# Routing two of four batches inside the last pass of the stage before, with counts in bfloat16

## What was changed

The routing code becomes functions that both stages call. Two sets of the same steps run for batches 0 and 1 inside the last head pass, hung on steps of its order (`first_rows` on TensorE, ScalarE and VectorE); batch 0's scatters are issued by GpSimd there, batch 1's at the begin of the expert stage, which then routes batches 2 and 3 only. The logits' small loads are issued before the loop of the heads. The one-hot tile, its sums, the ones and the triangle are bfloat16 (they are fp32 before), so the counting matmuls are too. The rows of batches 0 and 1 are laid over tiles that the last pass no longer reads (its weights, angles, TM and R), which now form one tensor.

```diff
+def count_ranks(nc, pe, s, r, b, i, bank):
+    pe.wait_ge(s["hot"], i + 1)
+    OH, to = r["OH"], bank[:, 0:NT * E3]
+    nc.tensor.matmul(to, r["trib"][:, :], OH[:, i, :, :].rearrange("p t e -> p (t e)"), start=True, stop=False)
+    for other in range(b):
+        nc.tensor.matmul(to.rearrange("p (t e) -> p t e", e=E3), r["ones"][:, :],
+                         r["RS"][:, other, None, :].broadcast_to([128, NT, E3]), start=False, stop=False)
+    for t in range(NT - 1):
+        last = nc.tensor.matmul(to[:, (t + 1) * E3:].rearrange("p (t e) -> p t e", e=E3), r["ones"][:, :],
+                                OH[:, i, t, None, :].broadcast_to([128, NT - 1 - t, E3]), start=False, stop=t == NT - 2)
+    last.then_inc(s["ranked"], 1)
...
+def send_rows(nc, pool, s, r, b, i, XA, slots, scattered):
+    pool.wait_ge(s["beside"], i + 1)
+    pool.wait_ge(s["slot_ready"], i + 1)
+    for t in range(NT):
+        nc.gpsimd.indirect_dma_start(out=slots, out_offset=bass.IndirectOffsetOnAxis(ap=r["SC"][:, b * NT + t:b * NT + t + 1], axis=0),
+                                     in_=XA[:, t, :], in_offset=None).then_inc(scattered, 16)
...
 # stage_ffn3, GpSimd
-                for b in range(B):
-                    pool.wait_ge(s["beside"], b + 1)
-                    pool.wait_ge(s["slot_ready"], b + 1)
-                    for t in range(b * NT, (b + 1) * NT):
-                        nc.gpsimd.indirect_dma_start(...)
+                for t in range(NT, 2 * NT):
+                    nc.gpsimd.indirect_dma_start(out=slots, ..., in_=early[1][:, t - NT, :], in_offset=None).then_inc(scattered, 16)
+                for i in range(2):
+                    send_rows(nc, pool, s, r, 2 + i, i, XAs[i], slots, scattered)
...
 # stage_ffn3, TensorE
-                turn_batch(0)
-                pe.wait_ge(s["ld"], 96)
-                pe.wait_ge(s["one"], 1)
-                logits(0)
-                turn_batch(1)
-                ranks(0)
-                logits(1)
-                turn_batch(2)
-                logits(2)
-                turn_batch(3)
-                ranks(1)
-                logits(3)
-                ranks(2)
-                ranks(3)
+                turn_batch(nc, pe, s, 2, 0, XAs[0], P[0:2], ident)
+                gate_logits(nc, pe, s, r, 0, XC[:, 0, :], P[2])
+                turn_batch(nc, pe, s, 3, 1, XAs[1], P[0:2], ident, used, (0,))
+                count_ranks(nc, pe, s, r, 2, 0, P[6])
+                turn_batch(nc, pe, s, 3, 1, XAs[1], P[0:2], ident, used, (1,))
+                gate_logits(nc, pe, s, r, 1, XC[:, 1, :], P[3])
+                count_ranks(nc, pe, s, r, 3, 1, P[7])
...
 # stage_heads, GpSimd, last pass
                         elif what == "ysum":
                             branch_sum(args[0], q, at)
+                            if isinstance(q, int) and args[0] == 4:
+                                pool.wait_ge(emptied, 16)
+                                send_rows(nc, pool, e, r, 0, 0, early[0], slots, scattered)
...
 # stage_heads, TensorE, last pass
+                    if key == ("score", 18, 3):
+                        turn_batch(nc, pe, e, 0, 0, early[0], both_banks, ident)
+                    elif key == ("score", 19, 2):
+                        pe.wait_ge(e["ld"], 96)
+                        gate_logits(nc, pe, e, r, 0, turned_rows, P[1])
+                    elif key == ("score", 21, 0):
+                        pe.wait_ge(e["one"], 2)
+                        count_ranks(nc, pe, e, r, 0, 0, P[2])
+                    elif key == ("score", 21, 3):
+                        turn_batch(nc, pe, e, 1, 1, early[1], both_banks, ident, freed)
+                    elif key == ("score", 22, 3):
+                        gate_logits(nc, pe, e, r, 1, turned_rows, P[1])
+                    elif key == ("value", 24, 24):
+                        count_ranks(nc, pe, e, r, 1, 1, P[2])
...
 # stage_heads, ScalarE, last pass
+                    if key == ("score", 17, 3):
+                        root_of(nc, act, e, r, 0, slice(0, 2 * NT))
+                    elif key == ("score", 19, 0):
+                        keep_turned(nc, act, e, 0, turned_rows, both_banks)
+                    elif key == ("score", 19, 3):
+                        keep_beside(nc, e, T, 0, early[0])
+                    elif key == ("score", 20, 3):
+                        gate_exponentials(nc, act, e, r, 0)
+                    elif key == ("score", 22, 1):
+                        keep_turned(nc, act, e, 1, turned_rows, both_banks)
+                        keep_beside(nc, e, T, 1, early[1])
+                    elif key == ("score", 24, 0):
+                        gate_exponentials(nc, act, e, r, 1)
...
 # stage_heads, VectorE, last pass
+                    if key == ("join", 7):
+                        row_moments(nc, r, T, 0, 0)
+                        row_moments(nc, r, T, 1, 1).then_inc(e["stat"], 1)
+                        row_statistics(nc, dve, e, r, 0, slice(0, 2 * NT))
+                        row_inverse(nc, dve, e, r, 0, slice(0, 2 * NT))
+                        row_norm(nc, e, r, T, 0, 0, early[0])
+                    elif key == ("norm", 4):
+                        row_norm(nc, e, r, T, 1, 1, early[1])
+                        dve.wait_ge(e["ld"], 96)
+                        shift_logits(nc, dve, link, e, r, 0, 0, P[1])
+                        choose_expert(nc, dve, link, e, r, 0, 0)
+                        place_rows(nc, dve, link, e, r, 0, 0, early[0], P[2])
+                    elif key == ("project", 4):
+                        shift_logits(nc, dve, link, e, r, 1, 1, P[1])
+                        choose_expert(nc, dve, link, e, r, 1, 1)
+                        place_rows(nc, dve, link, e, r, 1, 1, early[1], P[2])
```

More of the change, by code:

```diff
@@ L1 @@
 import itertools
+import math
 import numpy as np
@@ L1128, with route_tiles @@
 IDS, PROB = 2 * C, 2 * C + 1
-def stage_ffn3(nc, keep, PS, P, T, ident, upto_tri, d, slots, out):
+ROUTE_SEMS = ("stat", "var", "std", "inv", "normed", "beside", "xt_ready", "xc_ready", "lg_ready", "shifted", "exp", "sub", "hot",
+              "ranked", "slot_ready")
+def route_tiles(sb, spare):
+    parts, at = {}, 0
+    for name, shape in (("LG", [2, NT, E3]), ("A1", [2, NT, E3]), ("A2", [2, NT, E3]), ("st", [2 * NT, 6]), ("tmp", [4, 2 * NT]),
+                        ("RX", [7, 2 * NT]), ("va", [2 * NT]), ("mean", [2 * NT]), ("deviation", [2 * NT]), ("inverse", [2 * NT])):
+        size = math.prod(shape)
+        part = spare[:, at:at + size]
+        if len(shape) == 2:
+            part = part.rearrange("p (a c) -> p a c", a=shape[0])
+        elif len(shape) == 3:
+            part = part.rearrange("p (a t c) -> p a t c", a=shape[0], t=shape[1])
+        parts[name] = part
+        at += size
+    return {**parts, "gw": sb("gw", [C, E3]), "gb": sb("gb", [128, E3]), "ecol": sb("ecol", [128, E3]), "eslot": sb("eslot", [128, E3]),
+            "OH": sb("OH", [128, 2, NT, E3], BF16), "RS": sb("RS", [128, B, E3], BF16),
+            "ones": sb("ones", [128, 128], BF16), "trib": sb("trib", [128, 128], BF16), "SC": sb("SC", [128, TT], U32),
+            "tok": sb("tok", [128, TT]), "row_of": sb("row_of", [128, TT], U32)}
@@ new lines, in route_loads, with of_batch, turn_batch @@
+def route_loads(r, d):
+    return ((r["gw"][:, :], d["gate_w"]), (r["gb"][:, :], d["gate_b"].broadcast_to([128, E3])),
+            (r["ecol"][:, :], d["ecol"].broadcast_to([128, E3])), (r["eslot"][:, :], d["eslot"].broadcast_to([128, E3])),
+            (r["tok"][:, :], d["tok"]), (r["row_of"][:, :], d["row_of"]))
+def of_batch(b, halves=(0, 1)):
+    return slice(b * NT + 4 * halves[0], b * NT + 4 * halves[-1] + 4)
+def turn_batch(nc, pe, s, b, i, XA, banks, ident, free=None, halves=(0, 1)):
+    for h in halves:
+        pe.wait_ge(s["normed"], i * 2 + h + 1)
+        if i:
+            pe.wait_ge(s[free[h]], i * 2 - 1 + h if free[h] == "xc_ready" else i)
+        for t in range(4):
+            last = nc.tensor.transpose(banks[h][:, t * 128:(t + 1) * 128], XA[:, 4 * h + t, 0:C], ident[:, :])
+        last.then_inc(s["xt_ready"], 1)
@@ new lines, in gate_logits @@
+def gate_logits(nc, pe, s, r, i, XT, bank):
+    pe.wait_ge(s["xc_ready"], i * 2 + 2)
+    for t in range(NT):
+        last = nc.tensor.matmul(bank[:, t * E3:(t + 1) * E3], XT[:, t * 128:(t + 1) * 128], r["gw"][:, :], start=True, stop=True)
+    last.then_inc(s["lg_ready"], 1)
+def count_ranks(nc, pe, s, r, b, i, bank):
[9 more added lines that the diff above has]
+    last.then_inc(s["ranked"], 1)
@@ new lines, in root_of, with keep_beside, keep_turned @@
+def root_of(nc, act, s, r, h, half):
+    act.wait_ge(s["var"], h + 1)
+    nc.scalar.activation(r["deviation"][:, half], r["va"][:, half], ACT.Sqrt).then_inc(s["std"], 1)
+def keep_beside(nc, s, T, b, XA):
+    nc.scalar.activation(XA[:, :, C:2 * C], T[:, of_batch(b), :], ACT.Copy).then_inc(s["beside"], 1)
+def keep_turned(nc, act, s, i, XT, banks, other=False):
+    for h in range(2):
```

(105 more changed lines are left out.)

168 lines of the change are left out of this document (61 added, 107 removed).

## What the kernel has to compute

```python
t = t + _L3_attn_ref(_ln_t(t), ...)      # 4 groups of 4 heads; their sum goes through Wproj
t = t + _L3_ffn_ref(_ln_t(t), ...)

def _L3_ffn_ref(h, gate_w, gate_b, w1, b1, w2, b2):
    x = h.reshape(T, D)                                   # all 4 batches in one row: T = 4096
    probs = softmax(x @ gate_w + gate_b)
    idx = argmax(probs); prb = probs[idx]
    one_hot = jax.nn.one_hot(idx, E)
    pos = (cumsum(one_hot, axis=0) * one_hot).sum(-1) - 1 # a token's rank in its expert, over all batches
    kept = pos < C                                        # C = 640 slots for each of 8 experts
    buf = zeros((E, C, D)).at[idx, pos_safe].set(x, mode='drop')
    hmid = relu(einsum('ecd,edf->ecf', buf, w1) + b1)
    ybuf = einsum('ecf,efd->ecd', hmid, w2) + b2
    y_tok = ybuf[idx, pos_g] * (prb * kept)
    ...
```

## Baseline

| | |
|---|---|
| median of 3 runs | 2594.59 us (2593.18 to 2597.1) |
| the profiled execution | 2595.74 us |
| its span in the trace | 2593.5 us |
| TensorE busy | 2346.2 us, 90% |
| VectorE busy | 1814.3 us, 70% |
| ScalarE busy | 1410.9 us, 54% |
| GpSimd busy | 1261.7 us, 49% |
| TensorE, VectorE, ScalarE, GpSimd busy from 2380 to 2400 us | 17.99, 3.88, 11.55, 7.71 us |
| the same from 2400 to 2420 us | 14.81, 3.75, 4.14, 1.26 us |
| the same from 2420 to 2440 us | 15.36, 17.98, 7.54, 0.20 us |
| the same from 2460 to 2490 us | 6.86, 5.97, 0.00, 20.19 us |

### Profiler output for the unedited kernel

One profiled execution on the slowest core, in us unless ns is written; L12 is line 12 of the kernel. 1 busy time (PEld: TensorE's weight loads), 2 busy tenths in 40 slices (PEclk: granted clock), 3 DMA queues, 4 the chain that ended last, 5 costly groups with the idle time before them and its releaser, 6 DMA issues. The chain is left out here.

```text
span 2593.5 us, 51536 instructions
## 1 busy us (share of the span) xinstructions
PE 2346.2 (90%) x16829; PEld 1701.4 (66%) x16829; DVE 1814.3 (70%) x3640; ACT 1410.9 (54%) x2487; POOL 1261.7 (49%) x966
## 2 busy tenths in 40 slices
PE   6889978766999999999999999999999999999866
PEld 4666655554676767767676676766766776675655
DVE  5868757875768677686777768677686767766536
ACT  2135544433576665666666575665666656575223
POOL 1106671001374664846557375664746657373245
PEclk8999998878999999999999999999999999999778
DMA  3040300112411112111220212112111220210233
GB/s 121 1 104 10 90 11 16 63 38 57 142 38 41 41 39 55 24 47 37 46 59 16 55 37 45 44 32 55 30 41 37 46 58 16 55 21 17 79 116 101
DMA packets 82188, 128.13 MB, mean 49 GB/s; under 512 B 15824, under 2 KB 58240, under 8 KB 81728
## 3 DMA queue, kind: packets, MB, share of 16 engines
q1 hardware_dynamic: 77616, 119.47, 18.4%
q0 software_dynamic: 3024, 7.43, 0.9%
q10 hardware_dynamic: 1472, 0.24, 0.1%
HBM read 61.26 MB, written 20.79 MB: 32 GB/s over the span
## 5 line engine op out<-in xcount | busy, mean ns | idle before, releaser
L2671 ACT ACTIVATE a_PT<-PS 128x512 f32<-128x512 f32 (+1 forms) x1104 | 584.2, 565 | 365.3 <-PE PS L2527 244.1
L2381 POOL TENSOR_TENSOR a_KT<-a_PT 128x256 f32<-128x256 f32 (+2 forms) x175 | 349.5, 2008 | 457.9 <-ACT a_PT L2671 449.4
L2740 DVE TENSOR_REDUCE a_NM<-PS 128x2 fp32r<-128x512 f32 (+2 forms) x512 | 290.8, 612 | 131.8 <-PE PS L2471 72.7
L2381 POOL TENSOR_TENSOR a_KT<-a_KT,a_PT 128x1024 f32<-128x1024 f32 (+1 forms) x122 | 370.9, 3040 | 8.5
L2521 PE MATMUL PS<-a_QH,a_K 128*128 128x512 f32 (+3 forms) x768 | 292.0, 390 | 1.1 <-ACT a_PT L2671 1.0
L2752 DVE TENSOR_REDUCE a_MX<-PS 128x1 f32<-128x512 f32 (+3 forms) x432 | 265.9, 665 | 32.5 <-PE PS L2486 18.0
L2521 PE MATMUL PS<-a_QH,a_KSW 128*128 128x192 f32 (+3 forms) x832 | 264.6, 339 | 12.1 <-DVE a_NM L2740 10.5
L2486 PE MATMUL PS<-a_K,a_QH 128*128 128x512 f32 (+3 forms) x768 | 252.4, 404 | 9.3 <-DVE a_K L2727 7.9
L2522 PE MATMUL PS<-a_QL,a_K1B 76*128 76x512 f32 (+3 forms) x768 | 259.4, 348 | 0.0
L2471 PE MATMUL PS<-a_KSW,a_QH 128*128 128x256 f32 (+2 forms) x1024 | 196.8, 304 | 4.1 <-DVE a_QL L2724 4.1
L2471 PEld LDWEIGHTS PS<-a_KSW,a_QH 128*128 128x128 f32 x1024 | 162.4, 192 | 49.2 <-DVE a_NM L2740 19.4
(11 more groups left out here) (436 smaller groups left out, 5193.7 us busy)
## 6 DMA issues: line engine op xcount, KB each, us to landing
a_KWB<-a_KSW SPq DMA_DIRECT2D x64, 256.0 KB, 3.3
a_K1B<-a_K SPq DMA_DIRECT2D x32, 512.0 KB, 4.8
a_XC<-latents SPq DMA_DIRECT2D x16, 512.0 KB, 3.8
a_CKS<-latents SPq DMA_DIRECT2D x16, 512.0 KB, 4.6
a_CF<-latents SPq DMA_DIRECT2D x16, 448.0 KB, 4.1
slots<-in_empty_slots SPq DMA_DIRECT2D x1, 5160.0 KB, 19.8
f_XB<-slots SPq DMA_DIRECT2D x8, 645.0 KB, 5.7
c_EX<-in_experts SPq DMA_DIRECT2D x1, 4608.0 KB, 17.9
```

The source lines that it names most:

```text
L2381: nc.gpsimd.tensor_tensor(total, one_in, other_in, ALU.add).then_inc(s["added"], 1)
L2671: nc.scalar.activation(PT[:, to:to + width], turning(key)[:, 0:width], ACT.Exp).then_inc(s["taken"], 1)
L2740: nc.vector.tensor_reduce(NM[:, i, DH:].rearrange("p (h x) -> p h x", x=3)[:, h:h + 2, x], ring(key)[:, 0:2 * w].rearrange("p (h n) -> p h ...
```

## Timing with the edit

About level: a run takes 0.28% less time than it did.

The changed kernel takes 2588.13 us (median of 20 runs, 2583.77 to 2597.02) where the one before, run beside it, takes 2595.65 us: ratio 0.9972, 95% interval 0.9963 to 0.9982. So it is faster, by 7.5 us where 18.6 were forecast.

A forecast was written before the change was run, and what follows sets the result against it. No expert work starts until all scatters land, so the stage's first 70 us lie on the path; TensorE is busy 18 of 20 us in the last head pass. Sum: 2594.6 - 31 + 12 = 2576 us, range 2566 to 2588.

The forecast's parts named there:

- The expert stage: Begin of the expert stage: 8 scatters gone, 8 start at once, last landed near 39 us instead of 70; 31 us off.
- The last head pass: Last of 16 head passes: takes in the moved routing work and gives back 12 us.
- at full clock: TensorE in the last head pass: 16 transposes, 16 logit matmuls and 19 bfloat16 ones cost about 8 us.
- 2.5 of tail: End of the last head pass: placing batch 1 stands ahead of the last normalisation, about 2.5 us.
- a stall or two: Last head pass: waits that, with TensorE's work and the tail, make 12 us given back.
- mostly fit: ScalarE in the last head pass: its copies and two table loads, 1.3 us each, mostly fit.
- VectorE's part: VectorE in the last head pass: holes of 8.3 and 12.1 us hold most of its 16 us.
- The counts' number format: Routing of the two batches left in the expert stage: counts lose most of their 0.39 us per fp32 matmul.
- The strongest way to slower: Last head pass: in-order waits stall TensorE and VectorE at each handover, 35 us or more, giving 2600 us; slower 0.04.

## Review

### Why the prediction was right in direction and too large

**The expert stage: right.** The forecast took 8 of 32 scatters out of the stage, started 8 at its begin, put the slots of batches 2 and 3 at 17 and 25 us and the last landing at 39 us instead of 70. Measured from the stage's begin: batch 2's first scatter at 16.0, batch 3's at 26.6, the last at 35.4 with 2.6 us to land, 38.0. The stage up to the last scatter lost 31.9 us, where 31 were forecast.

**The last head pass: wrong, and the main cause of the outcome.** The forecast had it grow by 12 us: 8 of TensorE's work "at full clock", 2.5 of tail, the rest for "a stall or two". It grew by 25.6 us, from 38.8 to 64.4 between the last maxima joined and the begin of the expert stage, and gave back four fifths of what the stage had gained. The step that failed is "at full clock": the granted clock over that stretch fell from 0.97 to 0.76, which cost about 11 us that the forecast had at nothing. The second is the stalls, 7.5 us of idle time for 4. By the trace of one execution:

1. TensorE's own new work took 10.4 us. At full clock it takes 7.2: the 16 logits 3.84 (8 took 1.92 with the square root left out), the 16 transposes 2.1 (with the gate exponentials put earlier), the two counts 1.2. So the forecast's 8 was large enough, and 3.3 us of the 10.4 are the clock's. That 8 came near looks like luck in part: a logit is two rows of the profile, which the forecast seems to have priced as one, and neighbouring rows overlap (the 16 rows of one batch's logits, 0.34 us each, took 3.56 us at the low clock before the change).
2. The old attention matmuls of the pass took 7.7 us more, which wasn't in the forecast at all. With the 3.3 that makes 11.0 us for the low clock, the largest of the terms. With a 384-column dummy matmul put beside each eight-column logit, and so more work, the stretch is 59.0 us instead of 64.4; with seven of eight logits left out it is 56.1, 3.4 us beyond the 4.9 of the work.
3. TensorE was idle for 7.5 us more, where some 4 were allowed for. 2.7 of them are the wait behind ScalarE's two table loads, of which the forecast said that they "mostly fit". ScalarE had idle time in the window, but not there: the loads stand in the order between two runs of attention exponentials for which TensorE waits. 2.1 are the wait of batch 0's count, since its gate exponentials stood behind attention exponentials on ScalarE; 1.4 are two waits for the turned rows that ScalarE copies, and 1.3 lie in the tail. VectorE's part held: it was busy 18.7 us more, where 16 were forecast, and outside the tail it held TensorE up only for that count.

What brings the clock down can be told by counting, as each of seven kernels with the routing in the pass was profiled once.

| ahead of the fall in the pass | executions with a fall |
|---|---|
| batch 1's eight thin logits, bare | 3 of 3 |
| the same with dummies beside them, or with one logit of eight | 0 of 4 |
| TensorE waiting 2.1 to 2.2 us for batch 0's count | 6 of 6 |
| the same wait cut to 0.58 us | 0 of 1 |
| TensorE waiting 2.7 us behind the table loads | 4 of 5 |
| no such wait, the root left out | 0 of 2 |
| batch 0's eight thin logits, bare | 1 of 3 |

So thin matmuls amid dense ones, and short waits too, bring a lower clock for those behind them. The first pair is firm, the second rests on one execution with the short wait, and how often the table loads' wait and batch 0's logits do it is left open by so few. The part with batch 1's logits takes 17.6 us in all three executions with dummies and 19.8 to 21.6 in the three with the logits bare (the longest of these with fp32 counts). The count's wait is cut by putting its gate exponentials three attention exponentials earlier; beside the dummies that takes 2.3 us off the part that holds it. The part with the table loads takes 12.2 to 13.8 us with them and 10.4 without.

The low clock and the idle time aren't separate accounts: in single executions leaving out the root takes 5.95 us off the stretch, the dummies 5.36, both 7.47. The terms above are the trace's division and not savings that could be added; and up to batch 0's count the same instructions took 29.7 us in the changed kernel and 26.1 in the one with fp32 counts, so the size of the clock's term holds for the execution it is read from. Of the tail the forecast was near: the placing of batch 1 stands 1.65 us between the last value product (2434.70) and the normalisation (2436.35), and the part behind that takes 7.63 us where it took 6.84.

**What the experiments leave.** The shortest stretch of a kernel that computes all of it, with the dummies and the gate exponentials put earlier, is 56.1 us, 17.4 over the kernel before. There TensorE is busy 42.50 us, 10.6 more, and idle 6.8 us more. How much of that idle time is bound to routing in the pass was not tried.

**The counts' number format: right, and worth more than was said.** The forecast said only that the counts lose most of their cost. With the counts' tiles put back to fp32, the kernel is at 1.0016 of the one before (1.0001 to 1.0032) and the whole gain is gone, 11 us by the timed ratios. By the trace 6.2 of them lie in the expert stage, where batch 2's and batch 3's slots come 3.9 and 6.2 us later and hold up GpSimd's scatters, and 4.5 in the head pass from batch 0's count on.

**The strongest way to slower** that the forecast named was 35 us or more of stalls from in-order waits. The direction of that fear was right: a loss of 25.6 us came, but 7.5 of it as stalls.

### What to carry to other kernels

When work is moved off a slow stage into a dense one, price it there by what it does to its neighbours: thin matmuls and short gaps between dense matmuls cost the time they take and then a lower clock for themselves and those behind them, here about 11 us beside 7 of work. The clock differs between executions of the same instructions, so a gain read from one profile each is safer where several kernels show it. An engine's idle share over a window says nothing of whether an operation fits; look at whose results stand behind it in that engine's order. And once a chain is shortened so that it ends the stage, small formats on it (here the counts) can carry the whole gain.

### What the runs showed of the hardware

- With 16 wide matmuls (384 bfloat16 columns) added, the pass was 5.4 us shorter in the profiled execution, with a granted clock of 1.00 where it was 0.76 in the part with batch 1's logits; beside an eight-column fp32 logit of 0.24 us each added 0.06.
- The same instructions up to batch 0's count took 29.7 us in one execution, at a granted clock of 0.83, and 26.1 in another, at 0.98.
- A switch of ScalarE's table and back cost 2.8 us in all here: two loads of 1.28 us with the root of 0.22 between, and the next activation begins 0.01 us behind a load's end. The Trainium skill, page "ScalarE: Activation LUTs", section "What ACT_TABLE_LOAD costs", gives about 1283 ns for the load, with which the trace agrees. With a drain it gives about 2.66 us for each switch; this trace shows no drain, as two switches and the root took 2.8 us together, and the measurement decides.
- Eight transposes with small gaps did not lower the clock: without the root, batch 0's eight ran with gaps of 0.21 and 0.37 us, at 1.00.
- An indirect scatter of 128 rows takes GpSimd 0.96 us with 0.30 between, at the stage's begin too, beside the 2 MB store of the tokens.
